# Row scatters cut into pairs and ordered by rank, three expert pairs run singly, five weight loads moved into the loop, and work moved off VectorE in a fused transformer layer

## The diff under test

The sixteen scatters of batches 0 and 1 are issued in pairs, and the pairs wait for score maxima (`s1_max`) and exponentials (`s2_exp`) of the attention in the same iteration; those of batch 2, in the last batch, stay as they were. Those of batch 3 go by rank, both tiles of a rank together, with a semaphore for each two ranks; the rows of expert pair p (p < 4) are loaded once ranks up to 2p + 1 are in their slots, as the experts of a token's rank r are numbered r or higher. The first three expert pairs (`ALONE`) run singly, with unused products of ones (`spare_products`) between their steps and 28 ahead of them; the other 29 run as before. Of the twelve middle weight pairs (576 KB each) three are loaded ahead of the first rows, four between rows, and five in the loop. Both layer norms of the batches 0 to 2 move from VectorE to ScalarE, with a shift that GpSimd computes; the memory path's output is copied out of PSUM by ScalarE and scaled by VectorE later; the residual add becomes a product with the identity on TensorE and a copy on ScalarE. VectorE's copy of the inverse sums becomes a multiplication by one. A few semaphores are merged, which the cut leaves out, as it does the split of VectorE's loop body into functions.

```diff
                     need(sp, "res1", b)
                     sp.dma_start(xt[:], x_tok[b + 1]).then_inc(S["xt_in"], 16)
                 if a == 1:
-                    need(sp, "mix", a, 1)
+                    need(sp, "r_lin", a, 2)
                     for p in range(RING):
                         load_pair(sp, p)
                     for n in range(CHAINS):
...
@@ -406,25 +409,36 @@
             sp.wait_ge(S["xf_in"], 16 * (B + 1))
             sp.wait_ge(S["xt_in"], 16 * (B + 1))
 
+            def load_mid(p):
+                g = (p - MID_FROM) // LATE_GRP
+                sp.wait_ge(S["late"][g], late_count(g))
+                load_pair(sp, p)
+
             need(sp, "idx_slot", B - 1, NT)
-            for p in range(MID_FROM, MID_TO):
-                if (p - MID_FROM) % LATE_GRP == 0:
-                    g = (p - MID_FROM) // LATE_GRP
-                    sp.wait_ge(S["late"][g], late_count(g))
-                load_pair(sp, p)
+            for p in range(MID_FROM, MID_FROM + LATE_GRP - 1):
+                load_mid(p)
 
             def load_rows(p):
                 sp.dma_start(gath(p), xin_d[p * P:(p + 1) * P]).then_inc(S["gath"][p % GRING], 16)
 
-            need(sp, "slotted", B - 1)
+            need(sp, "slotted", B - 2)
             for p in range(GRING):
+                if p < TOPK // 2:
+                    sp.wait_ge(S["ranks"][p], 16 * 2 * NT)
                 load_rows(p)
+                if p == 0:
+                    load_mid(MID_FROM + LATE_GRP - 1)
+                if p < ALONE:
+                    load_mid(MID_FROM + LATE_GRP + p)
+            behind = {2 * n: p for n, p in enumerate(range(MID_FROM + LATE_GRP + ALONE, MID_TO))}
             follows = {p - MID_TO: p for p in range(MID_TO, PAIRS)}
             for p in range(PAIRS):
                 if p + GRING < PAIRS:
                     sp.wait_ge(S["hid"], 2 * (p + 1))
                     sp.wait_ge(S["idx_out"], p + 1)
                     load_rows(p + GRING)
+                if p in behind:
+                    load_mid(behind[p])
                 if p in follows:
                     sp.wait_ge(S["wd_mm"], p + 1)
                     load_pair(sp, follows[p])
...
@@ -480,6 +494,11 @@
                                             mhalf[:, 0:3 * NT], ALU.pow).then_inc(S["rstd"], 1)
                 else:
                     nc.gpsimd.tensor_tensor(rstd, rstd, mhalf[:, 0:NT], ALU.pow).then_inc(S["rstd"], 1)
+                if b < B - 1:
+                    nc.gpsimd.tensor_scalar(shift[:, 2], mv[:, :, 0], -1.0, None, ALU.mult).then_inc(S["shift"], 1)
+                    need(pool, "rstd", b, ln)
+                    need(pool, "shift", b, 2 * ln - 1)
+                    nc.gpsimd.tensor_tensor(shift[:, ln - 1], shift[:, 2], rstd, ALU.mult).then_inc(S["shift"], 1)
 
             def context_keys(b):
 
...
                             xin_d, bass.IndirectOffsetOnAxis(ap=idx[:, t, k:k + 1], axis=0), rows[:, t, :], None,
                             bounds_check=SLOTS - 1, oob_is_err=False).then_inc(S["slotted"], 16)
+
+            def last_into_slots(b):
+
+                for k in range(TOPK):
+                    for t in range(NT):
+                        if k == 0:
+                            need(pool, "idx_slot", b, t + 1)
+                            need(pool, "wrow", b, t + 1)
+                            need(pool, "x2", b, t + 1)
+                            need(pool, "keycol", b, 1)
+                        nc.gpsimd.indirect_dma_start(
+                            xin_d, bass.IndirectOffsetOnAxis(ap=idx_last[:, t, k:k + 1], axis=0), row_last[:, t, :], None,
+                            bounds_check=SLOTS - 1, oob_is_err=False).then_inc(S["ranks"][k // 2], 16)
 
             def rows_ready(b):
                 if b == 0:
...
@@ -515,7 +547,16 @@
                         context_keys(b)
                     if b >= 1:
                         rows_ready(b - 1)
-                        into_slots(b - 1, idx_slot, row, range(NT))
+                        for n in range(0, GRP, 2):
+                            if n:
+                                need(pool, "s1_max", a, n)
+                            into_slots(b - 1, idx_slot, row, (0,), (n, n + 1))
+                        need(pool, "s1_max", a)
+                        into_slots(b - 1, idx_slot, row, (1,), (0, 1))
+                        need(pool, "s2_exp", a, 2)
+                        into_slots(b - 1, idx_slot, row, (1,), (2, 3))
+                        need(pool, "s2_exp", a, 4)
+                        into_slots(b - 1, idx_slot, row, (1,), (4, 5))
                 if a is None:
                     pool.wait_ge(S["consts"], 16)
                     pool.wait_ge(S["xv_ev"], B)
...
@@ -527,6 +568,10 @@
                 if c is not None and a is not None:
                     need(pool, "high", c)
                     nc.gpsimd.tensor_tensor(rest[:], qk[:], parts[:, :, 0], ALU.subtract).then_inc(S["rest_r"], 1)
+                if b is not None and b >= 1:
+                    need(pool, "s2_exp", a, 6)
+                    into_slots(b - 1, idx_slot, row, (1,), (6, 7))
+                if c is not None and a is not None:
                     need(pool, "mid", c)
                     nc.gpsimd.tensor_tensor(parts[:, :, 2], rest[:], parts[:, :, 1], ALU.subtract).then_inc(S["low"], 1)
                 if b is not None:
...
@@ -551,12 +596,7 @@
                 into_slots(b - 1, idx_slot, row, (1,), range(3, 5))
                 norm_scale_of(b, 1)
                 into_slots(b - 1, idx_slot, row, (1,), range(5, TOPK))
-                for t in range(NT):
-                    need(pool, "idx_slot", b, t + 1)
-                    need(pool, "wrow", b, t + 1)
-                    need(pool, "x2", b, t + 1)
-                    need(pool, "keycol", b, 1)
-                    into_slots(b, idx_last, row_last, (t,))
+                last_into_slots(b)
 
             pipelined(iteration, last_batch)
 
...
@@ -643,6 +683,31 @@
                     need(act, "rsum_mm", b)
                     nc.scalar.activation(rsum_f[:].rearrange("p c t -> p (c t)"), M[:, 1, :], ACT.Copy).then_inc(S["rsum_ev"], 1)
 
+                def normalized(ln, dst, x_sem):
+                    need(act, "shift", b, 2 * ln)
+                    for t in range(NT):
+                        nc.scalar.activation(dst[:, t, 0:D], res[:, t], ACT.Identity, scale=rstd[:, t:t + 1],
+                                             bias=shift[:, ln - 1, t:t + 1]).then_inc(S[x_sem], 1)
+
+                def rows():
+                    prev(act, "row_out", b)
+                    if b >= 1:
+                        need(act, "slotted", b - 1)
+                    normalized(2, row, "x2")
+
+                def memory_moved():
+                    need(act, "lin_mm", a)
+                    lin = O[:, :, 0:NH * HV].rearrange("p t (h v) -> p t h v", v=HV)
+                    nc.scalar.activation(mix_a[:], lin[:, :, :, 0:HD], ACT.Copy).then_inc(S["r_lin"], 1)
+                    nc.scalar.activation(r_lin[:], lin[:, :, :, HD], ACT.Copy).then_inc(S["r_lin"], 1)
+
+                def residual_moved():
+                    need(act, "o_mm", a)
+                    need(act, "stats", a, NT)
+                    if b is not None:
+                        need(act, "x2", b)
+                    nc.scalar.activation(res[:].rearrange("p t d -> p (t d)"), SB[:, 512:1024], ACT.Copy).then_inc(S["res1"], 1)
+
                 def router_rows():
                     need(act, "x2_mm", b)
                     nc.scalar.activation(x2_f[:].rearrange("p c t -> p (c t)"), M[:, 0, :], ACT.Copy).then_inc(S["x2_ev"], 1)
...
+                if b is not None:
+                    rows()
+                if a is not None:
+                    residual_moved()
 
             def last_batch(b):
                 def moved(ready, dst, src, sem, t):
...
-                    act.wait_ge(S["wd_mm"], p + 1)
-                    if p >= YRING:
-                        act.wait_ge(S["scat"][(p - YRING) % CHAINS], 16 * ((p - YRING) // CHAINS + 1))
-
-                    nc.scalar.activation(yw[:, p % YRING, :], slot[p % 2][:, 0:D], ACT.Copy, scale=0.5).then_inc(S["yw"], 1)
+            def gate_tanh(p):
+                act.wait_ge(S["gu_mm"], p + 1)
+                if p >= 2:
+                    act.wait_ge(S["hgate"], p - 1)
+                nc.scalar.activation(htanh[:, p % 2, :], M[:, p % 2, 0:INNER], ACT.Tanh, scale=0.5).then_inc(S["htanh"], 1)
+
+            def inner_moved(p):
+                act.wait_ge(S["hid_mm"], p + 1)
+                if p >= 2:
+                    act.wait_ge(S["wd_mm"], p - 1)
+                nc.scalar.activation(hid_f[:, p % 2, :], slot[p % 2][0:INNER, 512:512 + P], ACT.Copy).then_inc(S["hid_ev"], 1)
+
+            def outputs_moved(p):
+                act.wait_ge(S["wd_mm"], p + 1)
+                if p >= YRING:
```

(160 more changed lines are left out.)

98 lines of the change are left out of this document (27 added, 71 removed).

## The computation

```python
x = layernorm(x + attn(x))        # (g * mem_out + (1 - g) * softmax_attn) @ Wo.T
x = layernorm(x + xattn(x, ctx))  # sigmoid(x @ wg.T) * (context attention @ wo.T)
w, sel = top_k(softmax(x @ gate_w.T), 8); w = w / sum(w)
pos = rank of (token, expert) among the tokens of that expert; valid = pos < 64
xin[expert, pos] = x[token]                       # rows scattered into slots
h = silu(xin @ wg) * (xin @ wu); out = h @ wd      # per expert, inner size 96
y[token] += w * out[expert, pos]                  # scattered back, added
x = layernorm(x + y)
```

## Baseline

| | before |
|---|---|
| time, median of 3 | 398.31 us (398.15 to 400.87) |
| the profiled execution: its own time, span | 397.23 us, 395.4 us |
| PE, DVE, ACT, POOL busy | 264.5, 233.8, 131.7, 163.7 us |
| 100 to 140 us: PE, DVE, ACT, POOL busy | 30.48, 26.45, 8.26, 23.36 us; granted clock 0.94 |
| 260 to 300 us: the same | 9.83, 8.17, 2.43, 18.26 us; clock 0.55, DMA share 0.86 |
| 300 to 340 us: the same | 40.00, 30.32, 17.54, 30.18 us; clock 1.00, DMA share 0.90 |
| 340 to 360 us: the same | 16.64, 11.74, 8.30, 16.04 us; clock 1.00, DMA share 0.61 |
| data moved | 66.62 MB, mean 168 GB/s, highest slice 382 GB/s |

### Profiler output for the unedited kernel

How to read it: one execution, slowest core, us unless ns; L and a number is a source line. 1 busy time by engine, 2 the same in 40 slices (tenths; PEclk the granted TensorE clock), 3 DMA queues, 4 the chain that set the end, 5 groups by cost and what they waited for, 6 DMA issues and landing times.

```text
span 395.4 us, 5446 instructions
## 1 busy us (share of the span) xinstructions
PE 264.5 (67%) x1793; PEld 169.4 (43%) x1793; DVE 233.8 (59%) x532; ACT 131.7 (33%) x234; POOL 163.7 (41%) x167
## 2 busy tenths in 40 slices
PE   7667686998898498898369784800069999991000
PEld 4554545666575265665235552600035555550000
DVE  0729654789677469668381755640037777770493
ACT  4400581049621059411087213300004444441022
POOL 2020022301527702547620066277406686875073
PEclk9695999899999869999759888755559999997555
DMA  7899629499994300953100079949987988655991
GB/s 249 214 121 330 204 49 125 121 276 358 382 211 149 130 17 2 138 119 110 62 0 2 27 238 323 259 133 284 279 241 172 151 149 150 90 65 68 319 364 59
DMA packets 47262, 66.62 MB, mean 168 GB/s; under 512 B 5979, under 2 KB 33241, under 8 KB 47234
## 3 DMA queue, kind: packets, MB, share of 16 engines
q1 hardware_dynamic: 39120, 56.52, 53.7%
q0 software_dynamic: 7680, 9.47, 13.0%
q10 hardware_dynamic: 434, 0.27, 0.3%
HBM read 36.45 MB, written 28.75 MB: 165 GB/s over the span
## 4 chain that ended last, share of the span: by engine, by line
PE 35%; DVE 16%; issue 12%; DMA 10%; ACT 8%; SPq 7%; another core or an unknown queue 5%; POOL 4%; POOLq 0%; DVEq 0%; ACTq 0%
PE M L1286 12%; SPq L378 7%; PE SA L1286 6%; DMA early<-early 5%; PE O L1286 5%; DVE nmax L880 4%; PE SB L1286 4%; POOL xin_d L497 4%; PE O L1759 3%; ACT probs L612 3%; DMA xin_d<-att_f,idx_last 2%; DVE early L1246 2%; DMA early<-acc_d 1%; DVE early L1252 1%
## 5 line engine op out<-in xcount | busy, mean ns | idle before, releaser
L571 POOL DMA_INDIRECT acc_d<-xp_t,idx_out x32 | 49.6, 1550 | 30.6 <-DVE idx_out L1222 17.0
L497 POOL DMA_INDIRECT xin_d<-row,idx_slot x48 | 47.6, 991 | 14.1 <-issue 14.1
L1286 PE MATMUL M<-middle 128*128 128x256 f32 (+3 forms) x144 | 32.0, 424 | 4.7 <-DMA middle<-router 1.3
L529 POOL TENSOR_TENSOR early<-early 128x1024 f32<-128x1024 f32 x3 | 6.4, 2134 | 62.1 <-ACT early L622 62.1
L1759 PE MATMUL O<-con,probs 128*128 128x128 f32 x40 | 9.4, 323 | 29.7 <-DMA probs<-xin_d 29.7
L1286 PEld LDWEIGHTS M<-middle 128*128 128x128 f32 (+1 forms) x144 | 22.5, 220 | 13.6 <-issue 7.2
L1286 PE MATMUL SA<-early 96*128 96x256 bf16 (+1 forms) x128 | 22.4, 305 | 8.9 <-DMA early<-early 3.7
L780 ACT ACTIVATE xp<-M 128x96 f32<-128x96 f32 x32 | 8.0, 250 | 59.9 <-PE M L1286 58.3
L880 DVE TENSOR_REDUCE nmax<-SA 128x4 f32<-128x1024 f32 x16 | 19.5, 1219 | 10.1 <-PE SA L1286 9.9
L1286 PE MATMUL O<-middle,early 128*128 128x256 f32 (+1 forms) x96 | 22.5, 383 | 3.0 <-DVE middle L920 2.5
L880 DVE TENSOR_REDUCE nmax<-SB 128x4 f32<-128x1024 f32 x16 | 19.5, 1220 | 8.1 <-remote 2.4
(11 more groups left out here) (261 smaller groups left out, 628.0 us busy)
## 6 DMA issues: line engine op xcount, KB each, us to landing
acc_d<-zeros SPq DMA_DIRECT2D x3, 2176.0 KB, 17.6
early<-early SPq DMA_DIRECT2D x48, 128.0 KB
early<-acc_d SPq DMA_DIRECT2D x24, 256.0 KB, 6.5
xin_d<-zeros SPq DMA_DIRECT2D x1, 5136.0 KB, 19.0
early<-wgu SPq DMA_DIRECT2D x12, 384.0 KB
middle<-wgu SPq DMA_DIRECT2D x12, 384.0 KB
probs<-xin_d SPq DMA_DIRECT2D x20, 160.5 KB
gu_sb<-wgu SPq DMA_DIRECT2D x8, 384.0 KB, 8.1
```

Of the source, the lines that this page charges most:

```text
L497: nc.gpsimd.indirect_dma_start(xin_d, bass.IndirectOffsetOnAxis(ap=idx[:, t, k:k + 1], axis=0), rows[:, t, :], None, bounds_check=SLOTS - ...
L529: nc.gpsimd.tensor_tensor(rest[:], qk[:], parts[:, :, 0], ALU.subtract).then_inc(S["rest_r"], 1)
L571: nc.gpsimd.indirect_dma_start(acc_d[p % CHAINS], bass.IndirectOffsetOnAxis(ap=idx_out[:, p:p + 1], axis=0), yw[:, p % YRING, :], None, bo ...
L1286: return nc.tensor.matmul(o, l, r, start=start, stop=stop)
```

## Measured

The edit saved 5.4% of the run time.

| | before | after |
|---|---|---|
| time, median | 398.76 us (10 executions) | 378.12 us (10 executions) |
| ratio | | 0.9464, 95% interval 0.9418 to 0.9511 |
| profiled execution: time, span, granted clock | 397.23, 395.4 us, 0.835 | 376.19, 374.3 us, 0.898 |
| PE, DVE, ACT, POOL busy | 264.5, 233.8, 131.7, 163.7 us | 273.0, 225.4, 142.5, 168.1 us |
| first scatter of batch 3 issued | 262.3 us | 239.9 us |

A forecast was written before the change was run, and what follows sets the result against it. It took unnamed waits in GpSimd's scatter bursts, then scatters landing before the expert loop, as the bound. 398.3 - 12 - 7 - 1 + 4 gave about 382 us, stated as 384 for caution, 375 to 395 in 8 cases of 10.

The forecast's parts named there:

- Bursts: Scatter bursts of batches 0 and 1: cutting them into pairs returns 8 us in the first iteration, 4 us in the second.
- the 4.42 us piece: Second burst: an unnamed wait of 4.42 us held by the chain; 4 us were counted back in that iteration.
- Early pairs: Before the expert loop: with scatters by rank, three pairs run before the last scatter lands, 6 us off.
- a warmer clock: TensorE at the start of the expert loop: a warmer clock gives perhaps 1 us.
- weights moved into the loop: Expert loop: five pairs of 576 KB, 7 to 8 us of transfer on busy queues; part of a 4 us charge.
- a new wait of ScalarE: ScalarE now waits in order for the last scatters to land; part of the 4 us charge.
- the 3 us net of the sum: Kernel's end: 6 us from early pairs and 1 us from the clock, against 4 us for weights and ScalarE's wait.
- Work off VectorE: Residual add (0.69 us in each of four batches) and normalizations leave VectorE; little on the chain, 1 us gained.
- The way to the other side: Bursts and loop: waits come with each scatter and only move, added waits and transfers cost, about 404 us; slower given 0.07.

The follow-up runs named there:

- the second run of eight: Kernel before with each burst of sixteen scatters cut once, the second eight issued after the last score maximum: ratio 0.9709, 11.6 us off.

## Review

### Why the prediction was right, and which terms of its sum were off

**What made the kernel faster** is the cutting of two bursts of sixteen row scatters, those of batches 0 and 1. With the scatters in pairs as its only change, the kernel before took 0.956 of its time, 17.6 us less of 401.8 us, where the whole change reaches 0.946. With the bursts back in the changed kernel the time was 0.991 of the kernel before's, and by the medians of all executions (402.5 and 401.8 us) no shorter at all. In each burst ScalarE stood 13.0 and 13.35 us ahead of its gate, 9 us of them after its product had ended, and VectorE 4.44 us, with no releaser named. TensorE stood 5.85 and 6.08 us, the second time for VectorE's subtraction, so that at least there it was held up through VectorE. With breaks in the run the gate waits 3 to 5 us, for its own product. A break by an unrelated GpSimd operation after every second scatter does as much as ties to the attention (0.957).

**The sum was 382 us, given as 384 with a range of 375 to 395, against 378.1 us measured.** Direction, range and main mechanism held. That the sum came within 4 us is in part luck: it had the bursts 5.6 us too small and the end 3 us too good, and 2 us were added for caution in the wrong direction. Its terms:

- *Bursts, 12 us (8 in the first iteration and 4 in the second).* The mechanism was right and the size too small: 17.6 us measured. The mis-sized part was the second burst. With the pairs alone, the way from the first burst's first scatter to the second's fell from 57.2 to 49.8 us, and from there to batch 2's first scatter from 56.6 to 46.6 us: 7.4 us and 10.0 us. The 4 us were the 4.42 us piece that the chain names, though the same ScalarE gate stood 13.35 us there and a second piece of 2.39 us followed. In the first burst the chain names 13.56 us, which gave back 7.4 us. So the chain's unnamed pieces priced neither burst. The first burst was a good measure for the second, as both hit the same instructions.
- *Early pairs, 6 us, and a warmer clock, 1 us, against 4 us for weights moved into the loop and for a new wait of ScalarE.* Measured together: nothing. With the end put back (scatters tile by tile, all rows and weights as before, no pair run singly) the kernel takes 0.947 of the time, with the new end 0.946. The step that failed was that three pairs can run before the last scatter lands. Their rows did come early (asked for 9.5 us after batch 3's first scatter instead of 26.0 us), but ScalarE's first tanh stood 6.8 us behind its product, until the run of scatters was over. The prediction had priced this hold-up in two bursts and did not apply it to the run that its own early pairs would go beside. With a pause in that run until the first tanh, the tanh follows its product at once, the stretch from batch 3's first scatter to the end falls from 134.4 to 128.4 us (133.1 us in the kernel before), and the kernel takes 0.9335 of the time. That is 5.0 us less than with the old end, timed in the same set, near the 3 us net of the sum, once the hold-up is gone. The clock was warmer, as predicted (0.79 granted in the 40 us from batch 3's first scatter, with unused products between the steps, against 0.58 before), but gave nothing that shows in the time. Of the 4 us against it, ScalarE's new wait cost nothing in the profile: its row writes at 159.3 and 203.3 us run without a wait, as the scatters ahead of them were issued by 147.1 and 193.7 us. The moved weights were not measured by themselves; the loop's step stays 2.00 us with five weight pairs loaded beside it.
- *Work off VectorE, 1 us.* Not measured alone. The change with the end put back (0.947) and the pairs alone (0.956) differ by this part and a few merged semaphores: 3.8 us, with intervals that overlap. A few microseconds at most, and possibly none.

**The way to the other side, that waits come with each scatter and only move,** is refuted twice: scatters in pairs cost no such wait at the gate, whether the pairs are tied to the attention or only spaced, and the time falls by 17 us.

**What stays open** is what the engines wait for in a long run of scatters, as the trace names no releaser, and whether it is the break or the slower pace that ends it. A third run was also left whole: batch 2's first eleven scatters go out without a break in every kernel here. Beside them an unnamed piece of 3.20 us stands in the chain of the changed kernel, and pieces of 5.4 us with the old end, 7.3 us with the pairs alone and 7.4 us with the pause. No run cuts this one.

### What to carry to other kernels

A long unbroken run of indirect DMAs from GpSimd is worth cutting, even where GpSimd has time for all of them in a row; here waits for other engines and a 1.37 us GpSimd operation after every second one did equally well. To find such a run, look for waits with an unnamed releaser on several engines that end around its last scatter. Before work is placed beside such a run, as with the early pairs here, ask whether that work will be held up by it. And price a repeated hold-up by how long each engine stood beyond its own input (here 9 us at the gate, for 7.4 and 10.0 us gained), not by the piece that one chain happened to pick.

### What the runs showed of the hardware that was not expected

The hold-up begins late: VectorE's long unnamed wait starts 12.8 us after a burst's first scatter (131.07 against 118.31 us), and 12.7 us in the second (188.18 against 175.51 us), after some ten scatters at 1.28 us each. It is not a fixed delay: with the bursts put back into the changed kernel the first such wait starts 9.0 us after the first scatter, and beside the second run of eight 8.2 us after it. The last wait of a burst of sixteen ends 2.4 to 4.1 us after the last scatter is issued, in the kernel before, in the changed one and with the bursts put back. The Trainium skill (Runtime: NRT & Kernel Launch, Instruction fetch mechanics) says that each engine's sequencer fetches its instructions through a DMA queue of its own, in blocks of 256; a fetch stuck behind scatters would look like this. The trace does not bear it out: while ScalarE waited in the second burst, and at the end of that wait, from 188 to 200 us, the kernel before has packets of one queue alone, the scatters', at a low share, and none of an instruction queue. This is the whole list of queues from 188 to 200 us (packets, MB, share); in the first burst, from 127 to 141.3 us, it too names the scatters' queue alone.

```profile
q0 software_dynamic: 344, 0.60, 14.2%
```

A second wait between engines showed in VectorE's copy of the inverse sums (128x512, float32): 0.43 us with no GpSimd operation beside it (the kernel before, at 208.07 us), up to 3.03 us beside a GpSimd operation on 128x1024, as in the timeline of the kernel with pairs alone:

```profile
148.13 3.03 DVE L960 COPY middle<-rsum 128x512 f32<-128x512 f32 x1
148.70 2.16 POOL L538 TENSOR_TENSOR early<-early 128x1024 f32<-128x1024 f32 x1
```

The Trainium skill (SBUF — State Buffer, Who interferes with whom) gives VectorE and GpSimd one shared pair of ports, held for a whole instruction while the other stands still, and counts a scalar operation among those that take it as a copy does. The trace agrees on both: the copy ends 0.3 us after the GpSimd operation does, and the change's multiplication by one in the copy's place takes the same 3.03 us in the same spot (at 142.85 us in the changed kernel). On average it takes 1871 ns, against 1892 ns for the copy in the kernel with pairs alone and 1633 ns in the kernel before, where less GpSimd work fell beside it.
